# Reordered roots and corrections, a base kept by columns, and a wider norm bound in a batched 64x64 pseudo-inverse

### Which function is being tuned?

```python
def _L0_conv_ref(W):
    W_eps = W + EPS * I
    alpha = 2.0 / (_fro(W_eps) + 1e-08)
    X = alpha * jnp.swapaxes(W_eps, -2, -1)
    for _ in range(NUM_ITERS):          # 5
        X = X @ (2.0 * I - W_eps @ X)
    residual = jnp.sqrt(jnp.sum((I - W_eps @ X) ** 2, axis=(-2, -1)))
    invalid = ~jnp.isfinite(X).all(axis=(-2, -1)) | ~jnp.isfinite(residual) | (residual > 1.0)
    X = jnp.where(invalid[..., None, None], jnp.linalg.pinv(W_eps), X)
    return X
...
x = x + _L0_conv_ref(_gn(x))            # x is (64, 16, 64, 64), float32
```

### What does the change do?

Five edits. The ScalarE evictions into `sq_in` write each 32x32 base with its two inner axes exchanged, and VectorE's transpose reads it in plain order. On ScalarE, the roots of base 2 stand ahead of the last Gram eviction of the next eighth, the factor's rows right behind that eviction, and the kept sums last. On VectorE, the correction of chunk c comes one place later, and those of chunks 2 and 3 stand behind the factor of base 1. In the near path the bound on the squared norm of I-AX is 4e-4 in place of 1e-5.

```diff
+            def squares_of(c):
+
+                return sq_in[:, :, chunk(c)].rearrange("p j s -> p s j")
...
-                nc.scalar.activation(sq_in[:, chunk(c), :], to[:, :, 0, 0:H], ACT.Copy)
+                nc.scalar.activation(squares_of(c), to[:, :, 0, 0:H], ACT.Copy)
...
-                done(nc.scalar.activation(sq_in[:, chunk(c), :], to[:, :, 0:H], ACT.Copy, scale=-1 / 256), "D", e, c)
+                done(nc.scalar.activation(squares_of(c), to[:, :, 0:H], ACT.Copy, scale=-1 / 256), "D", e, c)
...
-                done(nc.scalar.activation(sq_in[:, chunk(c), :], to[:, :, 0:H], ACT.Copy, scale=1 / 256), "M", e, c)
+                done(nc.scalar.activation(squares_of(c), to[:, :, 0:H], ACT.Copy, scale=1 / 256), "M", e, c)
...
                 if h < EIGHTHS:
                     gram(h, 2)
+                if t < EIGHTHS:
+                    roots(2, t)
+                if h < EIGHTHS:
                     gram(h, 3)
+                if t < EIGHTHS:
+                    factor_rows(2, t)
                 if 0 <= f < EIGHTHS:
                     keep_sums("X", f)
-                if t < EIGHTHS:
-                    roots(2, t)
-                    factor_rows(2, t)
...
-                nc.vector.transpose(ss, sq_in[:, :, :].rearrange("p s j -> p j s")).then_inc(s_sload, 1)
+                nc.vector.transpose(ss, sq_in[:, :, :]).then_inc(s_sload, 1)
...
                     if now and c < 3:
                         turn_rows(t, c)
                         pivots(1, t, 11 + 5 * c, 16 + 5 * c)
-                    if last and c:
-                        refined(g, c - 1)
+                    if last and c > 1:
+                        refined(g, c - 2)
                 if now:
                     pivots(1, t, 26, H)
                     factor(1, t, lambda: turn_rows(t, 3))
+                if last:
+                    refined(g, 2)
                 if last:
                     refined(g, 3)
...
-                near_link(nc.vector.scalar_tensor_tensor(good, whole, 1e-5, gone, ALU.is_le, ALU.max))
+                near_link(nc.vector.scalar_tensor_tensor(good, whole, 4e-4, gone, ALU.is_le, ALU.max))
```

### What did one profiled run look like?

The page is one execution under the profiler, slowest core; times in us unless marked ns, Lnnn a source line. Parts: engine busy times, 40 slices in busy tenths (PEclk is TensorE's granted clock), DMA queues, the critical chain, the costliest instruction groups (busy, mean ns, idle before and its releaser), DMA issues.

```text
span 2394.4 us, 113942 instructions
## 1 busy us (share of the span) xinstructions
PE 1468.7 (61%) x52024; PEld 1320.9 (55%) x52024; DVE 1723.9 (72%) x4035; ACT 407.0 (17%) x578; POOL 890.7 (37%) x1656
## 2 busy tenths in 40 slices
PE   2165276667657656765676576667433648369993
PEld 2155266556546555654565466556333548369893
DVE  2766988878779878878887788878444247576663
ACT  0021013222312222131222113223102101000000
POOL 0324555435454534545454555545323410000000
PEclk9577578677867777777777678777666758579997
DMA  4312112240331133132303311130020200000000
GB/s 110 85 38 56 54 39 56 66 100 10 68 100 49 39 82 83 21 74 69 79 13 100 71 41 40 37 76 4 3 73 2 56 14 2 10 0 0 0 0 3
DMA packets 282446, 109.18 MB, mean 46 GB/s; under 512 B 277888, under 2 KB 277888, under 8 KB 277888
## 3 DMA queue, kind: packets, MB, share of 16 engines
q1 hardware_dynamic: 279424, 101.62, 17.5%
q10 hardware_dynamic: 2560, 0.53, 0.1%
HBM read 68.16 MB, written 33.95 MB: 43 GB/s over the span
## 4 chain that ended last, share of the span: by engine, by line
DVE 39%; PE 31%; issue 13%; POOL 7%; SPq 3%; DMA 3%; ACT 1%; ACTq 1%; DVEq 0%; POOLq 0%
PE pair L644 19%; DVE hold L1365 9%; DVE tt L1363 9%; PE pair L966 7%; DVE dn L1359 4%; POOL ll L569 3%; POOL tp L567 3%; DVE rec L1357 2%; PE pair L884 2%; DMA out_dram<-xq 2%; DVE ll L1384 1%; DVE stats L1285 1%; DVE hold L1346 1%; DVE gg L1312 1%; PE pair L973 1%
## 5 line engine op out<-in xcount | busy, mean ns | idle before, releaser
L567 POOL TENSOR_TENSOR tp<-dn,ll 128x31 f32<-128x31 f32 (+15 forms) x744 | 362.0, 487 | 637.6 <-DVE dn L1359 608.8
L569 POOL TENSOR_TENSOR ll<-ll,tp 128x31 f32<-128x31 f32 (+15 forms) x744 | 399.1, 536 | 58.3
L1365 DVE TENSOR_TENSOR hold<-hold,tt 128x961 f32<-128x961 f32 (+30 forms) x744 | 384.0, 516 | 25.7
L1363 DVE TENSOR_TENSOR tt<-hold,dn 128x961 f32<-128x961 f32 (+30 forms) x744 | 378.1, 508 | 25.6
L644 PE MATMUL pair<-vv,factor_t 32*32 32x96 f32 (+1 forms) x4096 | 146.4, 308 | 145.5 <-DVE factor_t L1390 138.2
L644 PE MATMUL pair<-rows 32*32 32x64 f32 x8192 | 171.1, 248 | 95.4 <-issue 84.1
L644 PEld LDWEIGHTS pair<-vv,factor_t 32*32 32x32 f32 x4096 | 131.8, 144 | 153.2 <-DVE factor_t L1390 139.6
L644 PEld LDWEIGHTS pair<-rows 32*32 32x32 f32 x8192 | 155.8, 127 | 108.1 <-issue 96.2
L644 PE MATMUL pair<-vv 32*32 32x64 f32 (+1 forms) x8192 | 166.8, 232 | 53.5 <-issue 47.7
L644 PE MATMUL pair<-vv,gg 32*32 32x64 f32 x8192 | 163.8, 243 | 55.1 <-issue 54.9
L644 PEld LDWEIGHTS pair<-vv,gg 32*32 32x32 f32 x8192 | 150.2, 124 | 85.6 <-issue 85.1
(11 more groups left out here) (326 smaller groups left out, 2338.9 us busy)
## 6 DMA issues: line engine op xcount, KB each, us to landing
rows<-normed SPq DMA_DIRECT2D x256, 128.0 KB, 3.2
gx<-x_dram SPq DMA_DIRECT2D x16, 1024.0 KB, 5.0
normed<-gx SPq DMA_DIRECT2D x16, 1024.0 KB, 4.3
xq<-x_dram SPq DMA_DIRECT2D x128, 128.0 KB, 3.0
out_dram<-xq SPq DMA_DIRECT2D x128, 128.0 KB, 2.5
straight<-normed ACTq DMA_DIRECT2D x16, 16.0 KB, 2.0
old<-out_dram SPq DMA_DIRECT2D x16, 16.0 KB, 1.9
xs<-x_dram ACTq DMA_DIRECT2D x16, 16.0 KB, 1.9
```

What stands on the lines that cost most here:

```text
L567: link(nc.gpsimd.tensor_tensor(area, dn[:, k, k + 1:H].unsqueeze(2).broadcast_to([P, n, m]), ll[:, k, 0:m].unsqueeze(1).broadcast_to([P, n ...
L569: link(nc.gpsimd.tensor_tensor(ll[:, k + 1:H, 0:m], ll[:, k + 1:H, 0:m], area, ALU.subtract))
L1363: link(nc.vector.tensor_tensor(area, row.unsqueeze(2).broadcast_to([P, n, n]), down.unsqueeze(1).broadcast_to([P, n, n]), ALU.mult))
L1365: link(nc.vector.tensor_tensor(rest, rest, area, ALU.subtract))
```

### What were the times without the change?

| what | value |
|---|---|
| median of 3 runs | 2393.92 us (2389.76 to 2402.49) |
| profiled execution, time / span | 2396.22 us / 2394.4 us |
| busy, PE / DVE / ACT / POOL | 1468.7 / 1723.9 / 407.0 / 890.7 us |
| share of the chain that ended last, DVE / PE / issue | 39% / 31% / 13% |
| granted TensorE clock, mean | 0.753 |

### What happened to the run time?

The kernel now needs 1.8% more time.

| | before | after |
|---|---|---|
| median | 2395.12 us (4 runs) | 2437.98 us (2436.53 to 2445.01, 4 runs) |
| ratio after / before | | 1.0178, 95% interval 1.0159 to 1.0196 |
| span of the profiled execution | 2394.4 us | 2436.0 us |
| busy, PE / DVE / ACT / POOL | 1468.7 / 1723.9 / 407.0 / 890.7 us | 1459.5 / 1707.7 / 425.9 / 890.8 us |
| granted TensorE clock, mean | 0.753 | 0.758 |

What follows compares the result with a forecast made beforehand. VectorE was taken to pace the eight passes, with a 328 us general-path tail behind. Savings of 36 + 20 + 16 = 72 us gave about 2322 us with the chunk, 1994 without; predicted 1995 us, range 1965 to 2335.

Steps and rivals of the forecast that it cites:

- the likeliest case: All sixteen near maps pass, so the general path's chunk goes: 1995 us; passing was given 3 in 4.
- if the general path stayed: The tail's chunk of eight maps still runs and only the savings in the passes count: about 2322 us.
- a gain of 20 us: VectorE's corrections in the passes: the 7.70 us wait goes, a new one appears, about 20 us saved in all.
- a new one of 5 us: The first correction comes later and holds its PSUM half, so the next product starts later: some 5 us of new wait.
- The prediction's way to a slower kernel: Chunk stays and late corrections keep both PSUM halves from TensorE, 12 us in each of eight passes: 2418 us; slower 0.02.
- savings of 72 us: Sum claimed in the passes: 36 us for roots, 20 for corrections and 16 for the base transpose.
- The largest term: Tail from 2066 to 2394 us: with the norm of I-AX loosened to 4e-4, 328 us go; 3 in 4.
- likeliest to miss: Maps near the cutoff are the worst conditioned, so the norm of I-AX is the near-path condition they likeliest fail.
- The roots: Second base's roots ahead of the last Gram eviction save 8.2 us of VectorE's wait; 5 kept, seven times: 36 us.
- The base transpose: VectorE's transpose loading a base falls from 1906 to 1245 ns: 0.65 us x 24 = 16 us.
- taken as slack: ScalarE's scattered writes into the base were claimed to have slack; no cost was booked.

### Why was the prediction wrong?

Forecast were 1995 us in the likeliest case and 2322 us if the general path stayed. Measured were 2437.98 us against 2395.12 before: the kernel became slower, and a gain had been given 94 chances in 100.

**The main cause of the slowdown: the corrections stand later.** Moving them alone, on the kernel before, made it 2439.3 us, 44.6 us slower, which is the whole loss. The prediction booked this part as a gain of 20 us. In each pass VectorE's wait of 7.70 us for TensorE, ahead of the third correction, was to go, a new one of 5 us was to come, and nothing beyond. It had the right first link (the first correction holds its PSUM half, the next product starts late), and stopped there. It counted only VectorE's own waits. The correction is where three other engines are let go: TensorE may reuse the tile, SyncE may store, reload x and only then load the rows that stand behind in its list, and GpSimd gets the buffer for its next addition, ahead of the last rows of the factor. In one pass of the changed kernel TensorE stood idle 7.60 us for the first correction, and VectorE 2.09 us for TensorE, 5.94 us for rows, 3.98 us for roots and 2.15 us for GpSimd. A full pass took 223.6 us instead of 215.8. Over the span, set against the kernel with only the corrections put back, VectorE's waits for TensorE ahead of corrections fell by 25.2 us (105.8 to 80.6), and three others rose: for the rows' DMA from nothing to 37.7 us, for base 1's roots from 0.6 to 29.6, and for GpSimd ahead of the factor from 30.4 to 42.8. That is 54 us net, of the 57 between the two times. The prediction had named none of the three. With only the third correction behind the factor and the first two in their old places the kernel took 2390.53 us, so 47 us of the cost belong to the first two, one place later, and 10 us to the third. How the 47 us divide between the held PSUM tile, the DMA list and GpSimd's buffer, no run isolates.

The prediction's way to a slower kernel named a part of this mechanism, the held PSUM tiles. It took 12 us in each of eight passes to outdo savings of 72 us, and gave a slower kernel 2%. A net 7.8 us in a full pass was enough, since most of the savings that it was set against weren't there.

**The largest term: the general path didn't go (328 us forecast).** Its price was right: with all five near tests open the kernel took 2109.89 us, 328.1 us less. The step that failed is the choice of the norm of I-AX as the test that the near maps were "likeliest to miss". With the norm test fully open the kernel still took 2426.83 us; with the residual's bound of 1e-6 open alone it took 2116.43 us; with the tilt's open alone 2430.72 us. At least one map fails the near path's residual, and loosening the norm does nothing for it. The trace before could show that the chunk ran and what it cost, and nothing in it tells one test from another, as the prediction itself said. It then gave one of five tests 3 chances in 4 by an argument on conditioning that fits the residual as well.

**The roots: 36 us forecast, nearly nothing kept.** The prediction moved the second base's roots ahead of the last Gram eviction, to save 8.2 us of VectorE's wait in each of seven passes, and let the next base's load wait 3 us of that for the factor's rows. The roots did come early: in the changed kernel VectorE's wait for them fell from 80.7 to 28.3 us. With the corrections put back the kernel took 2380.66 us, 14 us under the kernel before for roots and layout together, where 52 were booked. The failed step is that the rest of a saving on VectorE is kept by the pass. VectorE came to the normalisation earlier and stood there, since the deviation hangs on TensorE's products. Waits ahead of that reciprocal over the span, before and with the corrections put back:

```profile
  ACT gm_ L1055: 9.3, 5
...
  ACT gm_ L1059: 41.6, 8
```

and VectorE's load of a base and its scaling by the roots, with the corrections put back:

```profile
L1352 DVE STREAM_TRANSPOSE hold<-sq_in 128x1024 f32<-128x1024 f32 x24 | 29.7, 1238 | 40.5 <-ACT vv L1140 24.6 <-ACT sq_in L1092 10.3 <-ACT gg L1074 5.7
L1390 DVE SCALAR_TENSOR_TENSOR ll<-ll,root 128x1024 f32<-128x1024 f32 x24 | 29.4, 1225 | 56.6 <-POOLq L571 30.4 <-ACT root L1133 26.1
```

The wait for roots ahead of the factor fell by 54.6 us (80.7 to 26.1). The wait for the factor's rows rose by 21.5 us (3.1 to 24.6), which is the 3 us in seven passes that the prediction had taken off. The wait for the deviation rose by 32.3 us (9.3 to 41.6), which it had put at nothing: by this account that is the term that took nearly all of the 36 us.

In three full passes the period was (1423.91 - 777.38) / 3 = 215.5 us, against 215.8 before. The gain lies at the ends: the factor of base 3 first comes 7.5 us earlier (346.28 in place of 353.77), the next five periods win 2.2 us together, and the sixth 7.4 us, of which the last loses 3.2 us again. Two of the waits for the deviation, timeline of VectorE in that kernel:

```profile
864.91 0.16 DVE L1305 RECIPROCAL gm_<-gm_ 128x1 f32<-128x1 f32 x1 [7.71 <-ACT gm_ L1059]
...
1079.20 0.16 DVE L1305 RECIPROCAL gm_<-gm_ 128x1 f32<-128x1 f32 x1 [5.15 <-ACT gm_ L1059]
```

Part of that wait was made by the change: it put the kept sums of X behind the factor's rows on ScalarE, and TensorE, whose total waits for those sums, couldn't begin the next products. It waited 3.60 us there; before it had been 1.64. With the sums ahead of the rows the kernel took 2368.68 us, 12 us better. That TensorE's order closes the loop in the full passes, and so takes the rest, is how the traces read, and no run isolates it.

The Trainium skill, in "Perfetto Trace Analysis", section "Tensor Engine Instruction (MATMUL, LD_WEIGHTS)", says that the queues of ScalarE, VectorE and GpSimd are strictly first in, first out. The traces agree: ScalarE's read of the kept sums, for which TensorE had stood idle since 843.67, started only at 846.93, behind the 1.93 us of rows listed ahead of it.

**The base transpose: 16 us forecast.** The transpose that loads a base into VectorE was to take what a plain one takes, and did: 1237 ns against 1901 (45.6 us of busy time became 29.7). ScalarE pays for it: an eviction into the base takes 612 ns instead of 383, and its busy time rose by 18.9 us. That was taken as slack, and whether it is, no run isolates. The work moved from the engine with most of it to one with 17% busy. How much of the 14 us above is its saving and how much the roots', no run isolates.

The Trainium skill's page "SBUF — State Buffer", section "Door 1: The DMA port swizzle", says that consecutive accesses to one 16-byte line of SBUF run at full rate and that each step to a new line costs extra. The traces agree: the read that stepped 128 bytes took 1901 ns and the plain one 1237 ns, and on the writing side the same exchange took 383 ns to 612 ns.

### What carries over to other kernels?

Before a reader of a shared buffer is moved later, list all that it lets go (the tile's next writer, the store, what stands behind that store in the DMA list, the next user of the buffer) and price each; here, in the pass shown, the wait for TensorE on the correction's own engine was 2.09 of 14.2 us. A wait that vanishes on the busiest engine is a gain only if no other engine closes the loop: compare the period of a pass, not the sum of idle time, and look at what the next wait of that engine hangs on. Where a path is taken by data, a profile gives its price and not its condition; a run with all the tests open and one with each open tells which test decides.

### What did the runs show that was not expected?

The gains and losses don't add. Roots and layout brought 14 us with the corrections in place and 1 us with them late. An exchange of the axes of a 32x32 base costs more on ScalarE's side than it saves on VectorE's: 664 ns less for VectorE's one transpose of 1024 elements, 229 ns more for each of ScalarE's four evictions of 256 elements, 916 ns in all. And the total time of a kernel with just the third correction moved, 2390.53 us, hides that its waits changed places: the 7.70 us for TensorE became 6.68 us for base 1's roots, which ScalarE takes behind sums of the same products. A releaser's total also misleads: TensorE's waits for corrections rose by 102 us and its waits for the factor fell by 97, while the kernel lost 43.
